# Graph layer, node groups: second bias of the small network added on VectorE, and the new value's statistics ahead of the joint variance

### What does this kernel compute?

```python
h = relu(layernorm(x))                      # 50000 nodes x 128
x = x + layer(h, edges, attr, ...)
# layer(x):
xn = layernorm(x, g1, b1)
msg = relu(xn[src] + edge_attr)             # 12500 edges
aggr = segment_sum(msg, dst)
h = (1.0 + eps_gin) * xn + aggr
h = relu(h @ Wg1 + bg1) @ Wg2 + bg2         # 128x128 each; bg2 is the bias in question
x = x + h
xn2 = layernorm(x, g2, b2)
f = gelu(xn2 @ Wf1 + bf1) @ Wf2 + bf2       # 128 -> 512 -> 128
return x + f
```

### What was edited?

TensorE no longer adds bg2: the pass with `ones` and `bg2_parts` is gone and the first product with Wg2 opens the accumulation in ps_g. Instead VectorE adds `bg2_tiles` (bg2 repeated over four tiles) to h in place, in the gin stage, one period before h and ps_g are added to x2; a new semaphore n_hb stands for n_h there. And on VectorE the statistics of x2 (`bn_stats` to raw3) move from behind the joint variance `var12` to in front of the aggregation that feeds it. The preparation of the split bias goes with the pass.

```diff
@@ preparation, VectorE
-            nc.vector.tensor_copy(ones[:, :], ones_f32[:, :])
-            nc.vector.tensor_copy(bg2_hi[:, :], bg2_rows[:, :]).then_inc(prep, 1)
+            for j in range(TILES):
+                last_tile = nc.vector.tensor_copy(bg2_tiles[:, j * P:(j + 1) * P], bg2_rows[:, :])
+            last_tile.then_inc(prep, 1)
...
-            nc.vector.tensor_tensor(bg2_lo[:, :], bg2_rows[:, :], bg2_hi[:, :].bitcast(f32), ALU.subtract).then_inc(prep, 1)
-            dve.wait_ge(prep, 5)
-            nc.vector.tensor_scalar(bg2_row1[:, :], bg2_lo[:, :], ident[:, 1:2], None, ALU.mult).then_inc(parts_ready, 1)
-            dve.wait_ge(parts_ready, 1)
-            for j in range(TILES):
-                last_part = nc.vector.scalar_tensor_tensor(out=bg2_parts[:, j * P:(j + 1) * P], in0=bg2_hi[:, :].bitcast(f32), scalar=ident[:, 0:1],
-                                                           in1=bg2_row1[:, :], op0=ALU.mult, op1=ALU.add)
-            last_part.then_inc(parts_ready, 1)
@@ period, VectorE
                     g = norm2
                     dve.wait_ge(n_psg, g.done())
-                    dve.wait_ge(n_h, g.done())
+                    dve.wait_ge(n_hb, g.done())
...
                     nc.vector.tensor_tensor(xT_lo[:, :], ps_x[:, :], xT_hi[:, :].bitcast(f32), ALU.subtract).then_inc(n_lo, 1)
+                if norm2:
+
+                    dve.wait_ge(n_x2, norm2.done())
+                    for j in range(TILES):
+                        last_raw = nc.vector.bn_stats(raw3[:, j, :], x2[norm2.slot(2)][:, j, :])
+                    last_raw.then_inc(n_raw3, 1)
                 if norm:
                     dve.wait_ge(n_raw2, norm.done())
...
                     nc.vector.scalar_tensor_tensor(out=var12[norm.slot(2)][:, TILES:2 * TILES], in0=var12[norm.slot(2)][:, 0:TILES], scalar=LN_EPS, in1=mv2[:, :, 1],
                                                    op0=ALU.mult, op1=ALU.add).then_inc(n_var2, 1)
-                if norm2:
-
-                    dve.wait_ge(n_x2, norm2.done())
-                    for j in range(TILES):
-                        last_raw = nc.vector.bn_stats(raw3[:, j, :], x2[norm2.slot(2)][:, j, :])
-                    last_raw.then_inc(n_raw3, 1)
+                if gin:
+
+                    dve.wait_ge(n_h, gin.done())
+                    h_flat = h[gin.slot(2)][:, :, :].rearrange("p j f -> p (j f)")
+                    nc.vector.tensor_tensor(h_flat, h_flat, bg2_tiles[:, :], ALU.add).then_inc(n_hb, 1)
                 if norm2:
                     dve.wait_ge(n_raw3, norm2.done())
@@ period, TensorE
-                    nc.tensor.matmul(ps_g[:, :], ones[:, :], bg2_parts[:, :], start=True, stop=False)
                     pe.wait_ge(n_aT, g.done())
                     for j in range(TILES):
-                        last_g = nc.tensor.matmul(ps_g[:, j * P:(j + 1) * P], aT[:, j * P:(j + 1) * P], wg2[:, :], start=False, stop=(j == TILES - 1))
+                        last_g = nc.tensor.matmul(ps_g[:, j * P:(j + 1) * P], aT[:, j * P:(j + 1) * P], wg2[:, :], start=(j == 0), stop=(j == TILES - 1))
```

More of the change, by code:

```diff
@@ L97, in gnn_layer @@
         bg1_col = sb("bg1_col", [P, 1])
-        ones_f32 = sb("ones_f32", [P, P])
-        ones = sb("ones", [P, P], f32r)
         bg2_rows = sb("bg2_rows", [P, P])
[L101 to L104, removed]
+        bg2_tiles = sb("bg2_tiles", [P, ROWS])
         bf2_col = sb("bf2_col", [P, 1])
@@ L203, in gnn_layer @@
         params_in, weights_in, consts_set, ident_ready, prep = sem("params_in"), sem("weights_in"), sem("consts_set"), sem("ident_ready"), sem("prep")
-        bf1_folded, parts_ready, fill_ready, table_filled = sem("bf1_folded"), sem("parts_ready"), sem("fill_ready"), [sem(f"table_filled_{k}") for k in range(FR)]
+        bf1_folded, fill_ready, table_filled = sem("bf1_folded"), sem("fill_ready"), [sem(f"table_filled_{k}") for k in range(FR)]
         index_in, edge_in, gathered = sem("index_in"), [sem(f"edge_in_{k}") for k in range(ER)], [sem(f"gathered_{k}") for k in range(GR)]
@@ L215, in gnn_layer @@
         n_var1, n_var2, n_w, n_r12, n_h, n_z = (sem(n) for n in ("n_var1", "n_var2", "n_w", "n_r12", "n_h", "n_z"))
-        n_psz, n_zT, n_psa, n_aT, n_psg, n_x2, n_gelu_hi, n_gelu_lo = (sem(n) for n in ("n_psz", "n_zT", "n_psa", "n_aT", "n_psg", "n_x2", "n_gelu_hi", "n_gelu_lo"))
+        n_hb, n_psz, n_zT, n_psa, n_aT, n_psg, n_x2, n_gelu_hi, n_gelu_lo = (sem(n) for n in ("n_hb", "n_psz", "n_zT", "n_psa", "n_aT", "n_psg", "n_x2", "n_gelu_hi", "n_gelu_lo"))
         n_raw3, n_mv3, n_var3, n_r3, n_nb3, n_xn2, n_res = (sem(n) for n in ("n_raw3", "n_mv3", "n_var3", "n_r3", "n_nb3", "n_xn2", "n_res"))
@@ L348, in _ @@
             nc.gpsimd.memset(ones_f[:, :], 1.0)
-            nc.gpsimd.memset(ones_f32[:, :], 1.0)
             nc.gpsimd.memset(neg_half[:, :], -0.5)
@@ L701, in _ @@
                 nc.vector.tensor_copy(wf2_hi[:, c, :], wf2[:, c, :])
-            nc.vector.tensor_copy(ones[:, :], ones_f32[:, :])
-            nc.vector.tensor_copy(bg2_hi[:, :], bg2_rows[:, :]).then_inc(prep, 1)
+            for j in range(TILES):
+                last_tile = nc.vector.tensor_copy(bg2_tiles[:, j * P:(j + 1) * P], bg2_rows[:, :])
+            last_tile.then_inc(prep, 1)
             dve.wait_ge(prep, 4)
             for c in range(SPLIT):
-                nc.vector.tensor_tensor(wf2_lo[:, c, :], wf2[:, c, :], wf2_hi[:, c, :].bitcast(f32), ALU.subtract)
-            nc.vector.tensor_tensor(bg2_lo[:, :], bg2_rows[:, :], bg2_hi[:, :].bitcast(f32), ALU.subtract).then_inc(prep, 1)
-            dve.wait_ge(prep, 5)
-            nc.vector.tensor_scalar(bg2_row1[:, :], bg2_lo[:, :], ident[:, 1:2], None, ALU.mult).then_inc(parts_ready, 1)
-            dve.wait_ge(parts_ready, 1)
-            for j in range(TILES):
-                last_part = nc.vector.scalar_tensor_tensor(out=bg2_parts[:, j * P:(j + 1) * P], in0=bg2_hi[:, :].bitcast(f32), scalar=ident[:, 0:1],
-                                                           in1=bg2_row1[:, :], op0=ALU.mult, op1=ALU.add)
-            last_part.then_inc(parts_ready, 1)
+                last_lo = nc.vector.tensor_tensor(wf2_lo[:, c, :], wf2[:, c, :], wf2_hi[:, c, :].bitcast(f32), ALU.subtract)
+            last_lo.then_inc(prep, 1)
             dve.wait_ge(bf1_folded, 1)
@@ L950, in period @@
                     transposes(ps_x, flat(xn2[g.slot(2)])).then_inc(n_psx, 1)
-            pe.wait_ge(parts_ready, 2)
+            pe.wait_ge(prep, 5)
             node_turns(pe, period)
```

### What did one profiled run look like?

The page is one execution under the profiler, slowest core; times in us unless marked ns, Lnnn a source line. Parts: engine busy times, 40 slices in busy tenths (PEclk is TensorE's granted clock), DMA queues, the critical chain, the costliest instruction groups (busy, mean ns, idle before and its releaser), DMA issues.

```text
span 1300.9 us, 25619 instructions
## 1 busy us (share of the span) xinstructions
PE 1087.0 (84%) x5468; PEld 841.3 (65%) x5468; DVE 1024.2 (79%) x5028; ACT 914.3 (70%) x1967; POOL 1128.7 (87%) x1192
## 2 busy tenths in 40 slices
PE   0788645245029999999999999999999999999998
PEld 0677645245016777777777777777777777777775
DVE  4999954345138898898989898988888898989882
ACT  2444422111018998989898999999998989898995
POOL 5765788787658999999999999999999999999995
PEclk9977885565558999999999999999999999999999
DMA  8996544333321222222222222222222222222220
GB/s 285 412 413 173 102 87 56 40 35 28 28 45 46 94 80 89 82 87 90 80 97 73 97 73 97 73 97 74 96 81 89 84 85 90 79 97 73 97 73 34
DMA packets 85984, 130.29 MB, mean 100 GB/s; under 512 B 20318, under 2 KB 34023, under 8 KB 85944
## 3 DMA queue, kind: packets, MB, share of 16 engines
q1 hardware_dynamic: 59212, 106.36, 23.8%
q0 software_dynamic: 20864, 12.85, 6.9%
q10 hardware_dynamic: 5868, 10.64, 2.7%
HBM read 71.47 MB, written 58.30 MB: 100 GB/s over the span
## 4 chain that ended last, share of the span: by engine, by line
PE 69%; POOL 11%; DVE 10%; issue 5%; DMA 4%; ACT 1%; SPq 0%; DVEq 0%; POOLq 0%; ACTq 0%
PE ps_h L881 21%; PE ps_y L896 13%; POOL aggregate_table L382 9%; PE ps_g L940 7%; PE ps_a L927 7%; PE ps_zy L863 7%; PE ps_y L891 4%; PE ps_y L893 4%; PE ps_y L892 3%; PE ps_x L863 3%; DMA aggregate_table<-sums,where_i 3%; PE ps_g L937 2%; DVE same L623 2%; DVE pre L651 1%; DVE ws L687 1%
## 5 line engine op out<-in xcount | busy, mean ns | idle before, releaser
L498 ACT ACTIVATE hT<-ps_h,bf_all 128x512 f32<-128x512 f32 x392 | 270.0, 689 | 7.3 <-PE ps_h L881 1.1
L398 POOL TENSOR_TENSOR hT_lo<-hT,hT_hi 128x512 fp32r<-128x512 f32 x196 | 246.3, 1276 | 3.3 <-ACT hT_hi L503 3.3
L382 POOL DMA_INDIRECT aggregate_table<-sums,where_i x100 | 166.1, 1661 | 61.0 <-issue 30.3
L430 POOL TENSOR_SCALAR xn<-x,r,nb 128x128 f32<-128x128 f32 x392 | 198.2, 518 | 19.8 <-POOL nb L424 19.8
L896 PE MATMUL ps_y<-hT,wf 128*128 128x512 f32 x392 | 200.4, 593 | 1.3 <-ACT hT L498 1.3
L415 POOL TENSOR_TENSOR r<-var,neg_half 128x8 f32<-128x8 f32 x98 | 162.6, 1659 | 26.1 <-DVE var L761 24.7
L881 PE MATMUL ps_h<-xT_hi,wf_hi 128*128 128x512 f32 x392 | 172.4, 440 | 0.6 <-DVE xT_lo L750 0.6
L817 DVE SCALAR_TENSOR_TENSOR z<-w,r,tab 128x128 f32<-128x128 f32 x392 | 123.9, 374 | 45.7 <-DMA tab<-aggregate_table 45.6
L881 PE MATMUL ps_h<-xT_lo,wf_hi 128*128 128x512 f32 x392 | 155.7, 397 | 0.0
L881 PE MATMUL ps_h<-xT_hi,wf_lo 128*128 128x512 f32 x392 | 155.0, 396 | 0.0
L503 ACT ACTIVATE hT_hi<-ps_h,bf_all 128x512 fp32r<-128x512 f32 x196 | 133.9, 683 | 0.0
(11 more groups left out here) (115 smaller groups left out, 2643.7 us busy)
## 6 DMA issues: line engine op xcount, KB each, us to landing
aggregate_table<-fill_rows SPq DMA_DIRECT2D x25, 1024.0 KB, 14.0
xn<-x_dram SPq DMA_DIRECT2D x98, 256.0 KB, 2.9
tab<-aggregate_table SPq DMA_DIRECT2D x98, 256.0 KB, 2.7
out_dram<-y SPq DMA_DIRECT2D x98, 256.0 KB, 2.0
dst_row_i<-dst_dram ACTq DMA_DIRECT2D x20, 256.0 KB, 3.7
attr<-edge_attr_dram ACTq DMA_DIRECT2D x20, 256.0 KB, 4.2
aggregate_table<-sums,where_i POOLq DMA_INDIRECT x100
dst_row_i<-dst_dram SPq DMA_DIRECT2D x4, 256.0 KB, 5.7
```

Of the source, the lines that this page charges most:

```text
L382: nc.gpsimd.indirect_dma_start(table, bass.IndirectOffsetOnAxis(where_i[k][0:parts, j:j + 1], 0), sums[k][0:parts, j, :], None, compute_op ...
L398: nc.gpsimd.tensor_tensor(hT_lo[:, c, :], hT[:, c, :], hT_hi[:, c, :].bitcast(f32), ALU.subtract).then_inc(n_gelu_lo, 1)
L430: last_xn2 = nc.gpsimd.tensor_scalar(xn2[g.slot(2)][:, j, :], x2[g.slot(2)][:, j, :], r3[:, j:j + 1], nb3[:, j:j + 1], ALU.mult, ALU.add)
L498: nc.scalar.activation(hT[:, c, :], ps_h[c % 3][:, :], ACT.Gelu, bias=bf1_all[:, c:c + 1]).then_inc(n_gelu, 1)
```

### How long did it take before?

| | |
|---|---|
| time, median of 3 runs | 1302.58 us (1301.81 to 1304.97) |
| the profiled execution: time, span | 1302.67 us, 1300.9 us |
| busy over the span: PE, DVE, ACT, POOL | 84%, 79%, 70%, 87% |
| busy in 500 to 900 us of the span: PE, DVE, ACT, POOL | 400.00, 357.57, 363.60, 380.21 us |
| granted TensorE clock in 500 to 900 us | 1.00 |
| POOL `r` (power) of `var12` starts, `xn2` ends, in one period | 903.78, 909.07 us |
| PE transposes of that `xn2` into ps_x start | 910.38 us |
| DVE add 128x512 of two SBUF operands (`attr_b`, L671, edge stage) | 673 ns median |
| DVE writes of `bg2_parts` before the groups (L712), four | 1.1 us in all |

### Did it help?

New time over old: 1.0128, so slower.

The kernel takes 1321.07 us (median of 4 runs, 1318.71 to 1321.84) against 1302.70 us for the kernel before: ratio 1.0128, 95% interval 1.0115 to 1.0140, so 18.4 us slower. The range of the prediction ended at 1311 us.

A forecast was written before the change was run, and what follows sets the result against it. TensorE sets the pace at 9.20 us a group, GpSimd close behind; after the change three engines meet near 9.0 to 9.1 us. Taking 9.10, 98 groups save 0.10 us each, 10 us in all: 1293 us, range 1282 to 1311.

The forecast's parts named there:

- the add just fits: VectorE, node groups: the added 128x512 add, about 0.67 us, fits into waits of 0.85 us a group, hardly 0.2 us left.
- GpSimd's own round: GpSimd, node groups: its own work with its gaps makes about 9.02 us a group.
- TensorE's saving: TensorE, node groups: one ps_g pass less saves 0.23 us a group, to 8.97 us; at most 22.5 us over 98 groups.
- The moved statistics: VectorE: 0.86 us of x2 statistics ahead of the joint variance delay power and xn2, mostly absorbed before ps_x.
- The loop of 9.05 us: Node groups: ps_x to power 2.60 plus 0.86 us, 5.29 to xn2's end, about 0.3 back; more if handovers cost more.
- the 9.10 us a group: Node groups: three engines meet near 9.0 to 9.1 us; with friction 9.10, 0.10 us less for each of 98 groups.
- The 0.3 us back to ps_x: Node groups: last part of the loop, from the end of xn2 to TensorE's ps_x, about 0.3 us.
- The other side that the prediction named: Node groups: longer loop through VectorE does not fit, group 9.30 us, about 1312 us; slower by over 0.3% had chance 0.23.

### Why was the prediction wrong?

The prediction was 1293 us, 10 us faster, with 1282 to 1311 us as the range; measured were 1321.07 us, 18.4 us slower.

**The main cause.** VectorE's single 128x512 add of bg2 to h reads two SBUF operands, and it is under way when GpSimd wants to start its power, the operation that raises the joint variances of the first two norms to -1/2. The power then takes 2.03 us in place of 1.65 us in every group. GpSimd was nearly as full as TensorE, so it became the bound: 9.37 us a group against 9.19 us, times 97, is 18 us. That the add at this moment is the cause is shown by three runs: with one-operand statistics of the same 0.67 us in the add's place the power was back at 1.65 us and the kernel took 1290.05 us; with the add itself moved 0.6 us later it took 1291.85 us; with the add cut into four instructions in its old place 1287.45 us.

The power grew by more than a group did. Start to start of GpSimd's operations, us, means over the groups from 450 to 1240 us:

| GpSimd's round | before | after |
|---|---|---|
| power of the joint variances, to the next operation | 1.62 | 2.00 |
| power of x2's variance | 1.09 | 1.09 |
| `nb` (minus the mean, times the power) and the wait for it | 0.57 | 0.41 |
| xn2 | 1.99 | 2.02 |
| hT_lo, two low parts | 2.48 | 2.48 |
| `res`, and the wait for the joint variance | 1.46 | 1.40 |
| a group | 9.20 | 9.39 |

Of the 0.38 us, 0.16 us came back at `nb` and 0.06 us at the wait for the joint variance. Over all 98 groups the round is 9.19 us before and 9.37 us after.

**The step that failed** is "the add just fits", and with it the term of GpSimd's own round, 9.02 us, which the prediction carried over unchanged into the new kernel. The add was counted as time of VectorE alone, 0.67 us against 0.85 us of waits. As time it was right: the add took 0.68 us and VectorE's waits shrank to make room for it. What was left out is that the add has a price on another engine, 0.38 us on GpSimd, which in a forecast group of 9.10 us had under 0.1 us to give; its round measured 9.37 us. The kernel before had a hint of it, VectorE's two-operand `w` and GpSimd's `nb`:

```profile
905.93 1.12 DVE L791 SCALAR_TENSOR_TENSOR w<-u,mv,g_eps 128x128 f32<-128x128 f32 x4
...
906.49 0.36 POOL L424 TENSOR_TENSOR nb<-neg,r 128x4 f32<-128x4 f32 x1
```

After the change `w` has ended 0.20 us before `nb` starts, and `nb` takes 0.20 us:

```profile
905.63 1.12 DVE L784 SCALAR_TENSOR_TENSOR w<-u,mv,g_eps 128x128 f32<-128x128 f32 x4
...
906.95 0.20 POOL L418 TENSOR_TENSOR nb<-neg,r 128x4 f32<-128x4 f32 x1
```

**TensorE's saving.** The pass taken off TensorE was to save 0.23 us a group, down to 8.97 us. That was right as a limit. It is not what is gained: the best of the kernels, with the add in four pieces, stood at 9.02 us a group, and in the changed kernel TensorE's matmuls lose 0.41 us a group, most of it waiting for xn2.

**The moved statistics.** The prediction let them delay the power by 0.86 us and be absorbed by the 1.3 us between xn2 and TensorE's ps_x. That holds: with the move alone and the bias still on TensorE the power came 0.78 us later, the 1.3 us shrank to 0.59 us, and the kernel took 1303.88 us beside 1303.85 us. The move even helps once the add is on VectorE: with the add there and the statistics not moved the kernel took 1346.39 us. In that trace the joint variance, an operation on four columns that takes 0.16 us alone, stands for 1.03 us until GpSimd's 1.30 us `res` is done, and VectorE has no gap left.

**The loop of 9.05 us and the 9.10 us a group.** This loop goes from ps_x to the power, to the end of xn2 and back to ps_x. With the add 0.6 us later the kernel came to 9.06 us a group and 1291.85 us, which is near, but GpSimd waited for nothing there except its own `nb`: it was GpSimd's round, forecast at 9.02 us, that set this figure, and the nearness of the loop's 9.05 us is in part luck. In the changed kernel the loop's parts are 3.79 us from ps_x to the power (forecast 3.46), since GpSimd is not free earlier, and 5.55 us from the power to the end of xn2 (forecast 5.29). The 0.3 us back to ps_x, for which the prediction named no row, measured 0.05 us.

**The other side that the prediction named**, a longer loop through VectorE of 9.30 us and 1312 us, had the direction and nearly the size, but a wrong mechanism: undoing the move, which should have cured it, cost 25 us.

The Trainium skill, page "SBUF — State Buffer", section "SBUF: two separate sides", says that VectorE and GpSimd share a pair of SBUF ports as an exclusive lock, and that a VectorE operation with two SBUF inputs or a GpSimd operation, whichever starts first, has it for its whole instruction. This case agrees where GpSimd's add into `res` is first: the joint variance ended 0.02 to 0.03 us after it in the two kernels with the longest hold, the changed one and the one with the statistics not moved. Where VectorE's add is first it agrees in direction: the power grew by 0.38 us, while the add was under way for 0.52 us of it. It does not agree where the power is first: an add that started 0.40 us into it took its usual 0.68 us, and there the measurement decides.

### What carries over to other kernels?

Before work is moved to VectorE, look at what GpSimd runs at that moment: here a VectorE instruction of two SBUF operands and 0.68 us cost GpSimd 0.38 us, and a GpSimd instruction of 1.30 us held a 0.16 us one of VectorE for 0.87 us more. What is lost so counts where the other engine has no gap. The place and the cut of the instruction mattered more than its length: with the add as one instruction the changed kernel was 18 us slower than before, with the same add 0.6 us later it was 11 us faster, and with the add cut in four 15 us faster. In an operation that nobody changed, a minimum and a maximum that both shift by the same amount (1646 and 1648 ns to 2027 and 2032 ns) are the mark of such a collision in the profile.

### What did the hardware show unexpectedly?

- A 128x4 VectorE operation of 0.16 us took 1.03 us when it started 0.29 us after GpSimd's 1.30 us add, and 0.53 us when it started 0.80 us after it. Both ended 0.02 to 0.03 us behind that add: it was held to the end of the other instruction, not slowed in proportion.
- GpSimd's 1.65 us power does not hold VectorE's add (0.68 us inside it), while its 1.30 us add holds VectorE's joint variance. An add of VectorE under way when the power started cost it 0.38 us; the same add started 0.40 us into the power cost nothing.
- Four adds of 128x128 took 0.91 us from the first to the last, against 0.68 us for one of 128x512, and the power beside them took 1.66 us, though they were under way for 0.77 us of it.
- With no add at all the changed kernel took 1296.88 us, 9 us more than with the add in four pieces. Most of that is GpSimd's xn2, 2.11 us of a group against 1.99 us: when GpSimd's operations run against VectorE's moved the time more here than the work that was left out. This is read from the two traces; no run separates it.
